# Rounding input rows on VectorE for four tiles at once, with a new order of a turn, in a two-layer transformer kernel

## The diff under test

The input rows of a group are rounded in one piece of 1,024 elements on VectorE (`round_x`), no longer tile by tile on GpSimd; `fp4_grid` does the part behind the scales, in six operations. The gated rows are rounded once a tile, 704 wide. ScalarE copies the second product of F and of G out of PSUM (into `uf`, `tu`) and raises `pair_free` for Q, F and G. The second normalization has its own buffers (`y2`, `st`, `mv`, `ve`, `rs`), and `x1b` is made in place in `z`. The steps stand in another order, N and the first normalization now in the head of the next group, and the last turn is written out without a head. The core of the diff (`turn(i, more)` is the loop's body; its last call has `more=False`, on GpSimd and VectorE alike):

```diff
+def fp4_grid(order, eng, x, out, rows, nb, scale, inv, y, m, before_out=None):
...
+    eng.tensor_tensor(yb, x.rearrange("p (b k) -> p b k", k=BLOCK), iv.unsqueeze(2).to_broadcast(wide), ALU.mult).then_inc(o.sem, o.one())
+    eng.tensor_scalar(mv.bitcast(U32), yv.bitcast(U32), 0x7F800000, None, ALU.bitwise_and).then_inc(o.sem, o.one())
+    eng.tensor_scalar(mv, mv, 1.0, HALF_STEP, ALU.max, ALU.mult).then_inc(o.sem, o.one())
+    eng.tensor_tensor(yv, yv, mv, ALU.add).then_inc(o.sem, o.one())
+    eng.tensor_tensor(yv, yv, mv, ALU.subtract).then_inc(o.sem, o.one())
+    return eng.tensor_tensor(out.rearrange("p (b k) -> p b k", k=BLOCK), yb, sc.unsqueeze(2).to_broadcast(wide), ALU.mult)
...
+MIX_HEAD = [("TX", 0), ("TX", 1), ("XQ", 0), ("Q", 0), ("Q", 1), ("F", 0), ("F", 1), ("XQ", 1), ("N", 0), ("N", 1), ("HT", 0)]
+MIX_BODY = [("F", 2), ("FD", 0), ("F", 3), ("TY", 0), ("XQ", 2), ("TY", 1), ("F", 4), ("G", 0), ("G", 1), ("HT", 1), ("F", 5), ("FD", 1), ("XQ", 3),
+            ("G", 2), ("G", 3), ("F", 6), ("HT", 2), ("F", 7), ("FD", 2), ("G", 4), ("G", 5), ("HT", 3)]
...
 MIX_TURN = [(k, n, 0) for k, n in MIX_BODY] + [
+    ("TX", 0, 1), ("TX", 1, 1), ("FD", 3, 0), ("XQ", 0, 1), ("Q", 0, 1), ("Q", 1, 1), ("D", 0, 0), ("F", 0, 1), ("D", 1, 0), ("F", 1, 1), ("XQ", 1, 1),
+    ("D", 2, 0), ("N", 0, 1), ("D", 3, 0), ("N", 1, 1), ("HT", 0, 1)]
+MIX_LAST = [(k, n, 0) for k, n, ahead in MIX_TURN if not ahead]
...
                     act.activation(eq[:, n, :], pair[pk][0][:, :], ACT.Exp, bias=T["bq"][:, n:n + 1])
+                    act.activation(rq[:, n, :], pair[pk][0][:, :], ACT.Relu, bias=T["bq"][:, n:n + 1]).then_inc(S[f"pair_free{pk}"].sem, 1)
...
+                    act.wait_ge(S["f_gated"].sem, S["f_gated"].now(i, 2 * t + half - 1)) if t else act.wait_ge(S["f_gated"].sem, S["f_gated"].before(i, 2 * GROUP - 1 + half))
+                    act.activation(tf[:, half, :], pair[pk][0][:, 0:HALF], ACT.Silu)
+                    act.copy(uf[:, half, :], pair[pk][1][:, 0:HALF]).then_inc(S[f"pair_free{pk}"].sem, 1)
...
+                    act.activation(tu[0:rows, n % 2, :], pair[pk][1][0:rows, :], ACT.Identity,
+                                   bias=T["bu"][0:rows, n:n + 1]).then_inc(S[f"pair_free{pk}"].sem, 1)
...
-            def round_x(i, t):
...
+            def turn(i, more=True):
+                pool.wait_ge(S["turned"].sem, S["turned"].now(i, TURN_USE["TY", 1] + 1))
...
+                if more:
+                    power(i + 1, 0)
+                power(i, 1)
...
+            def round_x(i):
+                dve.wait_ge(S["xn_ready"].sem, S["xn_ready"].now(i, GROUP))
+                rows = xn[:, :, :].rearrange("p t c -> p (t c)")
...
+                fp4_scales(o, dve, rows, P, GROUP * C // BLOCK, xamax, xscale, xinv)
+                fp4_grid(o, dve, rows, xq[:, :, :].rearrange("p t c -> p (t c)"), P, GROUP * C // BLOCK, xscale, xinv, qy, qm, before_out).then_inc(S["xq_ready"].sem, 1)
...
-                    dve.tensor_tensor(hf[:, half * HALF:(half + 1) * HALF], tf[:, half, :], pair[pk][1][:, 0:HALF], ALU.mult).then_inc(o.sem, o.one())
+                    dve.tensor_tensor(hf[:, half * HALF:(half + 1) * HALF], tf[:, half, :], uf[:, half, :], ALU.mult).then_inc(S["f_gated"].sem, 1)
...
+                dve.wait_ge(S["f_gated"].sem, S["f_gated"].now(i, 2 * t + 2))
+                fp4_scales(o, dve, hf[:, :], P, HF // BLOCK, amax, scale, inv)
+                fp4_grid(o, dve, hf[:, :], hq[:, :], P, HF // BLOCK, scale, inv, qy, qm, before_out).then_inc(S["hq_ready"].sem, 1)
...
+            def turn(i, more=True):
+                ahead = i + 1
+                gate_f(i, 1, (0, 1))
+                round_h(i, 1)
                 add_f(i, 0)
+                gate_f(i, 2, (0,))
                 gate_g(i, 0); gate_g(i, 1)
                 gate_f(i, 2, (1,))
+                round_h(i, 2)
                 add_f(i, 1)
+                if more:
+                    norm_x(ahead, ahead)
                 gate_g(i, 2); gate_g(i, 3)
+                gate_f(i, 3, (0,))
+                if more:
+                    round_x(ahead)
                 gate_f(i, 3, (1,))
+                round_h(i, 3)
                 add_f(i, 2)
                 gate_g(i, 4); gate_g(i, 5)
                 add_f(i, 3)
+                if more:
+                    q_elu(ahead, 0); q_elu(ahead, 1)
                 add_d(i, 0)
+                if more:
+                    gate_f(ahead, 0, (0,))
                 add_d(i, 1)
+                if more:
+                    gate_f(ahead, 0, (1,))
+                    round_h(ahead, 0)
+                add_d(i, 2)
+                if more:
+                    attend(ahead, 0)
+                add_d(i, 3)
+                if more:
+                    attend(ahead, 1)
+                    variance(ahead, 0)
                 variance(i, 1)
+                if more:
+                    norm_y(ahead, 0)
                 norm_y(i, 1)
...
+            with dve.Fori(0, NG - 1) as i:
+                turn(i)
+            turn(NG - 1, more=False)
```

More of the change, by code:

```diff
@@ L98, in fp4_values @@
                                    sc.unsqueeze(2).to_broadcast(wide), ALU.mult).then_inc(o.sem, o.one())
+def fp4_grid(order, eng, x, out, rows, nb, scale, inv, y, m, before_out=None):
+    o = order
+    yv, mv = y[0:rows, 0:nb * BLOCK], m[0:rows, 0:nb * BLOCK]
+    yb = yv.rearrange("p (b k) -> p b k", k=BLOCK)
+    sc, iv = scale[0:rows, 0:nb], inv[0:rows, 0:nb]
+    wide = [rows, nb, BLOCK]
+    eng.wait_ge(o.sem, o.n)
+    eng.tensor_tensor(yb, x.rearrange("p (b k) -> p b k", k=BLOCK), iv.unsqueeze(2).to_broadcast(wide), ALU.mult).then_inc(o.sem, o.one())
+    eng.wait_ge(o.sem, o.n)
+    eng.tensor_scalar(mv.bitcast(U32), yv.bitcast(U32), 0x7F800000, None, ALU.bitwise_and).then_inc(o.sem, o.one())
+    eng.wait_ge(o.sem, o.n)
+    eng.tensor_scalar(mv, mv, 1.0, HALF_STEP, ALU.max, ALU.mult).then_inc(o.sem, o.one())
+    eng.wait_ge(o.sem, o.n)
+    eng.tensor_tensor(yv, yv, mv, ALU.add).then_inc(o.sem, o.one())
+    eng.wait_ge(o.sem, o.n)
+    eng.tensor_tensor(yv, yv, mv, ALU.subtract).then_inc(o.sem, o.one())
+    eng.wait_ge(o.sem, o.n)
+    if before_out is not None:
+        before_out()
+    return eng.tensor_tensor(out.rearrange("p (b k) -> p b k", k=BLOCK), yb, sc.unsqueeze(2).to_broadcast(wide), ALU.mult)
 def fp4_round(order, eng, x, out, rows, nb, amax, scale, inv, y, m, before_out=None, floor=SCALE_MIN):
@@ L517, in phase_mix @@
         den = sb("den", [P, GROUP, 2])
-        y, z, x1b = sb("y", [P, GROUP, C]), sb("z", [P, GROUP, C]), sb("x1b", [P, GROUP, C])
+        y2 = sb("y2", [P, GROUP, C])
+        y, z = sb("y", [P, GROUP, C]), sb("z", [P, GROUP, C])
         x1T, hT = sb("x1T", [P, CC, N4]), sb("hT", [P, 6, N4])
[L520 to L526, removed]
+        th, tu = sb("th", [P, 2, N4]), sb("tu", [P, 2, N4])
+        xq, xqT = sb("xq", [P, GROUP, C]), sb("xqT", [P, 2, CC, P])
+        tf, uf, hf, hq, hqT = sb("tf", [P, 2, HALF]), sb("uf", [P, 2, HALF]), sb("hf", [P, HF]), sb("hq", [P, HF]), sb("hqT", [P, 6, P])
+        amax, scale, inv, qy, qm = (sb(n, [P, k]) for n, k in (("amax", HF // BLOCK), ("scale", HF // BLOCK), ("inv", HF // BLOCK), ("qy", GROUP * C), ("qm", GROUP * C)))
+        xamax, xscale, xinv = (sb(n, [P, GROUP * C // BLOCK]) for n in ("xamax", "xscale", "xinv"))
+        st, mv, ve, rstd = ([sb(f"{n}{k}", [P, GROUP, w] if w else [P, GROUP]) for k in range(2)] for n, w in (("st", 6), ("mv", 2), ("ve", 0), ("rs", 0)))
         mixed = sb("mixed", [P, GROUP, C])
@@ L577, in step @@
                         if n == 0:
-                            pe.wait_ge(S["z_ready"].sem, S["z_ready"].now(i, t + 1))
+                            pe.wait_ge(S["z_ready0"].sem, S["z_ready0"].now(i, t + 1))
                         last = pe.transpose(b[:, t, :], z[:, t, n * P:(n + 1) * P], T["ident"][:, :])
@@ L587, in step @@
                 elif kind == "XQ":
-                    pe.wait_ge(S["xq_ready"].sem, S["xq_ready"].now(i, n + 1))
+                    pe.wait_ge(S["xq_ready"].sem, S["xq_ready"].now(i, 1))
                     b = turn_for(i, kind, n)
                     for ch in range(CC):
-                        last = pe.transpose(b[:, ch, :], xq[:, n % 2, ch * P:(ch + 1) * P], T["ident"][:, :])
+                        last = pe.transpose(b[:, ch, :], xq[:, n, ch * P:(ch + 1) * P], T["ident"][:, :])
                     last.then_inc(S["turned"].sem, 1)
@@ L642, in _ @@
                 step(kind, n, 0)
-            with pe.Fori(0, NG) as i:
+            with pe.Fori(0, NG - 1) as i:
                 for kind, n, ahead in MIX_TURN:
                     step(kind, n, i + ahead)
+            for kind, n, ahead in MIX_LAST:
+                step(kind, n, NG - 1)
         @blk.scalar
         def _(act):
-            for n in ("turn_copied", "exp_done", "gate_done", "fgate_done"):
-                S[n].give(act)
+            S["turn_copied"].give(act)
```

(153 more changed lines are left out.)

11 lines of the change are left out of this document (2 added, 9 removed).

## The computation

```python
def _L0_attn_ref(x, ...):
    q, k, v = jnp.split(jnp.einsum('bsd,de->bse', x, Wqkv) + bqkv, 3, axis=-1)
    qp = jax.nn.elu(q) + 1.0
    kp = jax.nn.elu(k) + 1.0
    kv = jnp.einsum('bsd,bse->bde', kp, v)
    num = jnp.einsum('bsd,bde->bse', qp, kv)
    den = jnp.einsum('bsd,bd->bs', qp, jnp.sum(kp, axis=1))[..., None]
    x = layer_norm(x + num / (den + 1e-6), g1, b1)
    gate = jnp.einsum('bsd,dh->bsh', x, Wg) + bg
    up = jnp.einsum('bsd,dh->bsh', x, Wu) + bu
    ffn = jnp.einsum('bsh,hd->bsd', jax.nn.silu(gate) * up, Wd) + bd
    return layer_norm(x + ffn, g2, b2)

def fp4_quant_dequant(x):                       # blocks of 16
    scale = jnp.maximum(jnp.max(jnp.abs(xb), axis=-1, keepdims=True) / 6.0, 1e-12)
    return (_GRID[jnp.searchsorted(_MID, jnp.abs(xb / scale))] * jnp.sign(xb) * scale).reshape(shape)

def _L0_ffn_ref(x, w_gate, w_up, w_down):       # each fp4_linear rounds both of its operands
    return fp4_linear(jax.nn.silu(fp4_linear(x, w_gate)) * fp4_linear(x, w_up), w_down)

xn = _layernorm(x)
x = x + _L0_attn_ref(xn, ...) + _L0_ffn_ref(xn, ...)
xn = _layernorm(x)
x = x + _L1_attn_ref(xn, ...) + _L1_ffn_ref(xn, ...)
```

## Where the time went without the edit

| what | value |
|---|---|
| time, median of 3 runs | 2443.4 us (2440.11 to 2445.59) |
| profiled execution: its time, its span | 2445.01 us, 2443.3 us |
| TensorE (PE) busy over the span | 2093.8 us, 86% |
| VectorE, ScalarE, GpSimd busy over the span | 1048.1, 1397.7, 580.6 us |
| in 366 to 427 us, busy of 61 us: PE, VectorE, ScalarE, GpSimd | 53.17, 40.29, 13.99, 31.74 us |
| granted TensorE clock in 366 to 427 us | 0.94 of full speed |
| F (L599), first and second weight, over 66 halves | 101.9 and 91.6 us busy |
| Q (L585) in 130 to 820 us, seven turns | 28.3 us busy |
| transpositions TX (L572) in the same stretch | 14.0 us busy |
| ScalarE: Silu of F (L700), of G (L709) | 463 and 686 ns each |
| VectorE: product of F (L810) in the same stretch | 521 ns each |

### One profiled run, no edit

The page is one execution under the profiler, slowest core; times in us unless marked ns, Lnnn a source line. Parts: engine busy times, 40 slices in busy tenths (PEclk is TensorE's granted clock), DMA queues, the critical chain, the costliest instruction groups (busy, mean ns, idle before and its releaser), DMA issues. The chain is left out here.

```text
span 2443.3 us, 34831 instructions
## 1 busy us (share of the span) xinstructions
PE 2093.8 (86%) x10301; PEld 911.3 (37%) x10301; DVE 1048.1 (43%) x2663; ACT 1397.7 (57%) x1978; POOL 580.6 (24%) x713
## 2 busy tenths in 40 slices
PE   2886988888889888466564999999999999999998
PEld 1443555455455455244342222222222222222227
DVE  8565676676676766666764033313200000000002
ACT  2221212212212222355554999999999999999982
POOL 5115255444543642434442000000010000000000
PEclk8997999999999999677786999999999999999999
DMA  6100000000000000021222000111110000000004
GB/s 178 60 0 1 1 0 0 0 0 0 0 0 0 0 0 0 1 86 43 86 86 76 22 20 27 27 27 27 27 44 27 21 20 25 26 26 26 26 1 147
DMA packets 58918, 72.24 MB, mean 30 GB/s; under 512 B 12670, under 2 KB 50344, under 8 KB 58856
## 3 DMA queue, kind: packets, MB, share of 16 engines
q1 hardware_dynamic: 52584, 67.48, 8.9%
q10 hardware_dynamic: 5696, 2.38, 0.4%
q0 software_dynamic: 576, 1.57, 0.2%
HBM read 45.31 MB, written 26.08 MB: 29 GB/s over the span
## 5 line engine op out<-in xcount | busy, mean ns | idle before, releaser
L1582 ACT ACTIVATE s_e<-s_sc 128x1024 f32<-128x1024 f32 (+1 forms) x1056 | 980.2, 1003 | 54.6 <-PE s_sc L1613 47.2
L1613 PE MATMUL s_sc<-s_q,s_k 99*128 99x512 bf16 x2048 | 537.6, 383 | 26.0 <-DMA s_q<-softmax_shift 24.2
L1625 PE MATMUL s_ob<-s_e,s_v 128*32 128x512 f32 x4096 | 547.1, 606 | 0.1
L1613 PEld LDWEIGHTS s_sc<-s_q,s_k 99*128 99x128 bf16 x2048 | 158.7, 98 | 534.6 <-ACT s_e L1582 392.1
L1737 DVE COPY s_o<-s_ob 128x512 f32<-128x512 f32 x32 | 22.1, 691 | 676.2 <-PE s_ob L1625 676.2
L1625 PEld LDWEIGHTS s_ob<-s_e,s_v 128*32 128x32 f32 x4096 | 80.6, 108 | 218.8 <-ACT s_e L1582 129.4
L709 ACT ACTIVATE m_th<-m_mm,t_bg 128x512 f32<-128x512 f32 (+1 forms) x48 | 32.9, 686 | 220.6 <-PE m_mm L632 220.6
L1970 POOL DMA_INDIRECT x_rows<-o_routed,t_slot_row x4 | 3.9, 982 | 612.4 <-DVE o_routed L2038 612.4
L700 ACT ACTIVATE m_tf<-m_mm 128x352 f32<-128x352 f32 x66 | 30.6, 463 | 201.5 <-PE m_mm L599 201.4
L599 PE MATMUL m_mm<-t_wgq,m_xqT 128*128 128x352 f32 x264 | 101.9, 512 | 42.7 <-DVEq L870 32.6
L632 PE MATMUL m_mm<-m_x1T,t_wg 128*128 128x512 f32 (+1 forms) x192 | 106.9, 684 | 18.3 <-ACT m_x1T L665 9.4
(11 more groups left out here) (310 smaller groups left out, 3005.8 us busy)
## 6 DMA issues: line engine op xcount, KB each, us to landing
qk_parts<-p_partsT SPq DMA_DIRECT2D x48, 256.0 KB, 2.7
s_q<-qk_parts SPq DMA_DIRECT2D x192, 64.0 KB
s_k<-qk_parts SPq DMA_DIRECT2D x192, 64.0 KB
t_x<-in_L_attn_x SPq DMA_DIRECT2D x8, 512.0 KB, 3.9
hn_rows<-t_hn SPq DMA_DIRECT2D x8, 512.0 KB, 3.8
x_rows<-t_x SPq DMA_DIRECT2D x8, 512.0 KB, 4.6
t_v<-x_rows SPq DMA_DIRECT2D x8, 512.0 KB, 8.3
out<-t_v SPq DMA_DIRECT2D x16, 256.0 KB, 2.5
```

Source lines behind the costliest of these rows:

```text
L1582: act.activation(ex_of(s)[:, 0:n], sc[s % BANKS_][:, 0:n], ACT.Exp, scale=D ** -0.5).then_inc(S["exp_done"].sem, 1)
L1613: last = pe.matmul(sc[s % BANKS_][:, j * 512:(j + 1) * 512], ks[h][:, kt * P:(kt + 1) * P], qs[h][:, qc * 512:(qc + 1) * 512], start=True, ...
L1625: last = pe.matmul(ob[h][32 * qc:32 * qc + 32, :], vh[h][:, kt, :], ex_of(s)[:, j * 512:(j + 1) * 512], start=kt == 0, stop=kt == KT - 1)
```

## Measured

Change in run time: -3.8%.

The kernel takes 2350.68 us after the change (2348.95 to 2351.77), against 2444.47 us in the same runs of the kernel before: a ratio of 0.9618, 95% interval 0.9606 to 0.963, that is 93.8 us less. Forecast were 60 us less and a range down to 2,335 us. The granted clock counts as well as the waits, so both are shown.

A forecast was written before the change was run, and what follows sets the result against it. TensorE was taken to bound the mix stage, busy some 87%. Shorter waits (48 us over 8 turns) and the last turn's dropped head (about 12) gave 60 us together: 2,383 us, range 2,335 to 2,425.

The forecast's parts named there:

- The banks' waits go: Mix stage: with ScalarE copying the second half out and freeing banks, nearly all of TensorE's 5.5 us a turn there goes.
- Waits from 12 to 6 us a turn, 48 us in 8 turns: Mix stage: TensorE's waits fall from 12 to about 6 us a turn, which gives 48 us over 8 turns.
- a longer wait at the fourth tile: Mix stage: input rounding stands ahead of the fourth tile's gated rows on VectorE; their transposition may then wait 3 us.
- The rounding on VectorE, 6 to 7 us a turn and perhaps 3 us of wait: Mix stage: VectorE's input rounding adds about 6 to 7 us a turn; the fourth tile's transposition may wait 3 us.
- The saving set against it: VectorE in the mix stage: merged halves and GpSimd's lighter load save some 6 us a turn.
- The head of the last turn, 12 us: Last turn of the mix stage: no next group's head; gated halves 5.9 us, with queries and transpositions about 12.
- the slower outcome: Mix stage: VectorE's unbroken 7 to 9 us blocks starve TensorE, 9 us a turn more, clock sinks: 2,500 us; chance 0.06.

## Afterwards

### Why the prediction was right, and where its sum fell short

The forecast was faster, by 60 us, to 2,383 us; measured were 93.8 us, to 2,350.7 us.

**Main cause.** ScalarE now copies the gated products out of PSUM and hands the banks back, so TensorE no longer waits until VectorE reaches its product in program order. With that alone undone in the new kernel it took 2419.65 us, 69 us more: 41 us of waits, and 21 us by which the same products took longer. The kernel needs the other parts for it: the same hand-back put alone into the old kernel gained 20 us (2422.8), since other waits, at the gated rows, at the normalization and for ScalarE's own copy, took the place of the removed ones. The other parts without it gained 23 us against the old kernel, and writing out the last turn accounts for 17 us by itself. So some 50 of the 93.8 us come only of the hand-back and the other parts together. Which other part (the attention and normalization moved into the head, the merged rounding of gated rows, separate buffers) clears those wasn't isolated; only two were excluded. The place of the third tile's first gated product changes nothing measurable (2352.95 us with it put back), and rounding on VectorE is no help at all.

**The banks' waits go: right.** Forecast was that nearly all of 5.5 us a turn would go. These waits are absent after the change. But the forecast put these 44 us over 8 turns down to the copies alone; put alone into the old kernel they removed the same waits, others grew in their place, and 20 us were gained. The forecast didn't weigh that. The attention's banks, which VectorE still hands back, cost 0.5 us a turn, 0.2 before.

**Waits from 12 to 6 us a turn, 48 us in 8 turns: near.** They fell from 12.2 to 7.5 us a turn; over the stage idle time ahead of products fell by 43.4 us. The terms that the forecast names, 12 less 5.5 for the banks plus 0.6 for a longer wait at the fourth tile, make about 7 rather than 6.

**The rounding on VectorE, 6 to 7 us a turn and perhaps 3 us of wait: right in kind, the wait too small.** Its six operations on 1024 elements take 1.22 us four times and 0.69 us twice, 6.3 us; by plain scaling from 525 and 344 ns at 352 elements it would have been 8.1, so the estimate was better than the working it names. The saving set against it came: VectorE was busy 64.4 us a turn before and 62.7 after. The fourth tile's transposition then waits 4.5 us, not 3 (2.4 before). With the input rounding put back on GpSimd and all else as after, the kernel took 2331.9 us: the part that the change is named for costs 19 us.

**The head of the last turn, 12 us: somewhat low.** Written out alone in the old kernel it gave 17 us.

**The step that failed was to count waits only.** The sum took the clock for a danger of the slower outcome and gave it no term in the likely one. Waits and the unused head came to 43.4 + 12.4 us, a little under the 60 forecast. What lifts the gain to 93.8 is that for the same products TensorE was busy 716.5 us before and 684.4 us after: 32 us. Most of that is the clock. In the mix stage 92 us of TensorE's busy time fell into stretches with a granted clock of 0.5 (1.2 GHz) before, and 39 us after; at 2.4 GHz that work takes half, so the clock is worth about 25 of the 32 us, an estimate that leaves out the unused head. The rest wasn't broken down.

Before, the first four products of G stood behind four waits of 0.15 to 1.18 us and took 3.67 us at 1.2 GHz (granted clock 0.52); after, 1.88 us at 2.4 GHz (1.00). The first product of F stood behind a wait of 4.41 us and took 2.71 us; after, 1.35 to 1.45 us. The one place of a turn that still runs at half the clock (0.50) is the one behind the 4.5 us wait at the fourth tile.

The Trainium skill, "TensorE: Matmul & The Clock Gate", section "HAM oscillation — how this bites in real kernels", describes such a loss in a loop whose long waits for a DMA make the clock fall, so that the work behind each starts slow. The 2.71 against 1.45 us of F behind its long wait agree with it; the string of short waits ahead of G is not the case told there.

### What to carry to other kernels

Where TensorE waits for a bank that a busy engine gives back in program order, let an engine with time copy the contents out and give it back; but count what takes the wait's place, since the same edit was worth 20 us in one surrounding and 48 and 69 us in two others. Where a stage is bound by TensorE, price a wait with the slower products behind it: here 43 us of waits removed brought 32 us more, about 0.7 us for each; between the other runs it was 0.3 to 0.6 us, so this is no fixed rate. A block of work that is moved to an engine with slack in the sum still costs where it stands ahead of something that is due: 6.3 us of rounding a turn cost 19 us over the kernel.

### What was not expected of the hardware

Behind four waits of 0.15 to 1.18 us, with a few transpositions between them, TensorE ran its next four products at its lower level (granted clock 0.52 over 3.46 us). Short waits don't always bring that: with the third tile's first gated product put back behind the first G products in the kernel after, waits of 1.00 and 0.94 us stood at the same place, and the four products took 1.98 us.

A product on VectorE of two SBUF tensors can be slowed by GpSimd, one of an SBUF and a PSUM tensor was not. Before and after, the gated product (tf with PSUM, tf with its copy):

```profile
L810 DVE TENSOR_TENSOR m_hf<-m_tf,m_mm x66: 520/520/522, 204.1 to 968.6; 128x352 f32<-128x352 f32 x66
```

```profile
L820 DVE TENSOR_TENSOR m_hf<-m_tf,m_uf x64: 512/526/1045, 204.1 to 857.9; 128x352 f32<-128x352 f32 x64
```

In the kernel after, 29 of the 64 took longer than 0.54 us, each while GpSimd worked, and none of the other 35 overlapped with GpSimd; before, 32 of the 66 overlapped with it, and all took 520 to 522 ns.

So copying a product out of PSUM frees the bank early but opens the later product to GpSimd. The Trainium skill, "SBUF — State Buffer", section "SBUF: two separate sides", says that VectorE and GpSimd lock each other out of a shared pair of ports, among other cases when VectorE reads two SBUF inputs; the 522 and 1045 ns at most agree.
